# An output bias added to the residual on GpSimd in place of rank-two products on TensorE

**Trace summary.** How to read it: one execution, slowest core, us unless ns; L and a number is a source line. 1 busy time by engine, 2 the same in 40 slices (tenths; PEclk the granted TensorE clock), 3 DMA queues, 4 the chain that set the end, 5 groups by cost and what they waited for, 6 DMA issues and landing times.

```text
span 260.9 us, 3569 instructions; the slowest of 8 cores (256.5 to 260.9 us)
## 1 busy us (share of the span) xinstructions
PE 239.3 (92%) x1184; PEld 146.7 (56%) x1184; DVE 187.2 (72%) x256; ACT 146.8 (56%) x270; POOL 142.8 (55%) x159
## 2 busy tenths in 40 slices
PE   7989889999879899999998999999999999997981
PEld 7768668644325344335886888654543545475740
DVE  2479899978547989845696158967589898266852
ACT  3556641476368568561677343387675686507452
POOL 2099860749059777530078029039895867218333
PEclk9999999999979999999999999999999999998998
DMA  6997769970910130029449469771000000000004
GB/s 162 301 347 219 171 143 245 222 182 16 227 45 5 23 138 3 3 55 309 148 154 211 93 142 211 189 187 43 3 4 0 3 4 0 0 3 3 0 0 161
DMA packets 12122, 28.50 MB, mean 109 GB/s; under 512 B 4421, under 2 KB 4679, under 8 KB 11208
## 3 DMA queue, kind: packets, MB, share of 16 engines
q1 hardware_dynamic: 12104, 28.28, 40.9%
HBM read 14.44 MB, written 1.05 MB: 59 GB/s over the span
## 4 chain that ended last, share of the span: by engine, by line
PE 49%; DVE 14%; POOL 12%; DMA 10%; issue 7%; ACT 5%; SPq 1%; POOLq 0%; DVEq 0%; ACTq 0%
PE x L1240 9%; PE g L1357 8%; PE g L1220 7%; PE g L1200 6%; PE o_acc L1266 6%; DMA raw<-c_wv 4%; DMA raw<-c_wk 4%; PE x L1319 3%; PE s_acc L1282 3%; POOL acc L506 3%; DVE acc L979 2%; DMA prob<-xT 2%; POOL w_lo L456 2%; DVE acc L969 2%; POOL w_lo L575 2%
## 5 line engine op out<-in xcount | busy, mean ns | idle before, releaser
L922 DVE TENSOR_REDUCE neg_max<-x 128x2 f32<-128x1024 f32 x64 | 75.4, 1214 | 18.1 <-PE x L1240 17.9
L705 ACT ACTIVATE prob<-g 128x512 f32<-128x512 f32 x112 | 60.9, 596 | 31.3 <-PE g L1357 30.8
L1357 PE MATMUL g<-q_stack,k_stack 98*128 98x512 f32 x128 | 47.9, 443 | 4.9 <-ACT prob L705 3.1
L1357 PEld LDWEIGHTS g<-q_stack,k_stack 98*128 98x128 f32 x128 | 22.1, 190 | 40.9 <-ACT prob L705 24.7
L1240 PE MATMUL x<-k_stack,q_stack 96*128 96x512 f32 x128 | 39.0, 406 | 1.1 <-DMA q_stack<-o_lo 0.7
L506 POOL TENSOR_TENSOR acc<-prob 128x512 f32<-128x512 f32 x16 | 21.5, 1370 | 18.7 <-DMA q_stack<-prob 11.3
L1266 PE MATMUL o_acc<-prob,values 128*32 128x512 f32 x224 | 30.7, 620 | 0.2
L1240 PEld LDWEIGHTS x<-k_stack,q_stack 96*128 96x128 f32 x128 | 23.0, 189 | 9.3 <-DVE neg_max L922 2.9
L506 POOL TENSOR_TENSOR acc<-res,prob 128x512 f32<-128x512 f32 x16 | 21.4, 1366 | 10.6 <-PE s_acc L1282 5.7
L534 POOL TENSOR_TENSOR ln<-bn_mv,eps 128x1 f32<-128x1 f32 x12 | 3.1, 258 | 39.1 <-DVE bn_mv L1013 39.0
L518 POOL TENSOR_TENSOR acc<-acc,prob 128x512 f32<-128x512 f32 x18 | 24.0, 1356 | 0.3
(11 more groups left out here) (173 smaller groups left out, 451.6 us busy)
## 6 DMA issues: line engine op xcount, KB each, us to landing
k_stack<-prob SPq DMA_DIRECT2D x42, 128.0 KB, 2.4
q_stack<-o_hi SPq DMA_DIRECT2D x16, 128.0 KB, 4.9
q_stack<-acc SPq DMA_DIRECT2D x14, 128.0 KB, 2.3
prob<-xT SPq DMA_DIRECT2D x4, 256.0 KB, 5.9
prob<-a_wq SPq DMA_DIRECT2D x4, 256.0 KB, 9.0
acc<-rotary SPq DMA_DIRECT2D x2, 512.0 KB, 7.9
res<-rotary SPq DMA_DIRECT2D x2, 512.0 KB, 10.9
raw<-a_wv SPq DMA_DIRECT2D x1, 1024.0 KB, 8.4
```

Source lines behind the costliest of these rows:

```text
L705: act.activation(p_tile(layer, n)[:, c], G[i % NG][:, :], ACT.Exp, scale=SCALE).then_inc(g_evac, 1)
L922: dve.reduce_max(neg_max[:, a % 2, col:col + 2], X[n % NX][:, :].rearrange("p (t k) -> p t k", t=2), AX.X, negate=True).then_inc(x_done, 1)
L1357: pe.matmul(g_bank(("score", layer, n, c))[:, :], k_stack[0:98, slot, P * kt:P * kt + P], q_stack[0:98, slot, :], start=True, stop=True).t ...
```

**Timings so far.**

| what | before |
|---|---|
| median of 3 runs | 261.32 us (260.94 to 263.06) |
| the profiled execution's own time | 262.68 us |
| span of its slowest core (core 7) | 260.9 us |
| spans of all cores | 256.5 to 260.9 us |
| granted TensorE clock, all cores | 0.984 to 0.997 |
| PE busy | 239.3 us (92%), 1184 matmuls |
| DVE busy | 187.2 us (72%) |
| ACT busy | 146.8 us (56%) |
| POOL busy | 142.8 us (55%) |
| chain that ended last, by engine | PE 49%, DVE 14%, POOL 12%, DMA 10%, issue 7%, ACT 5% |
| chain that ended last, two transfers | raw<-c_wv 4%, raw<-c_wk 4% |

**Reference program.**

```python
def attention(x, Wq, bq, Wk, bk, Wv, bv, W0, b0):     # 16 heads of 32
    q, k, v = rope(x @ Wq + bq), rope(x @ Wk + bk), x @ Wv + bv
    p = softmax(q @ k.T / sqrt(32))                   # by head
    return (p @ v) @ W0 + b0

x = layernorm(x + attention(x, ...))                  # SELF
x = layernorm(x + cross_attention(x, ctx))            # CROSS, no biases
x = layernorm(x + ffn(x))                             # FFN
```

**Change tried.** The bias is read from memory as 128 equal rows into `o_raw`, ahead of the four loads of `x`, and GpSimd adds it to each quarter of `res` as that lands. VectorE waits for these sums. The row load, its split, the stack rows and the four bias matmuls are gone.

```diff
-        bias_ones = sb("bias_ones", [P, P], F32R)
@@ SyncE
-            sp.dma_start(o_raw[0:1, :], d["a_bo"]).then_inc(bo_in, 16)
...
-            sp.wait_ge(zeros_ready, 1)
-            sp.dma_start(bias_ones[98:100, :].bitcast(F32), inv_sum[0:2, 0:P]).then_inc(ones_rows, 16)
...
-            sp.wait_ge(bo_hi, 1)
-            sp.dma_start(q_stack[98:99, 0, :].bitcast(F32), inv_sum[0:1, :]).then_inc(bo_rows_in, 16)
-            sp.wait_ge(bo_lo, 1)
-            sp.dma_start(q_stack[99:100, 0, :].bitcast(F32), o_raw[0:1, :]).then_inc(bo_rows_in, 16)
...
             sp.wait_ge(acc_added, acc_count(NGRP - 1, 1, NC - 1))
+            sp.wait_ge(o_scaled, NGRP - 1)
+            sp.dma_start(o_raw[:, :], d["a_bo"]).then_inc(bo_in, 16)
             for t in range(QT):
                 sp.dma_start(res[:, t], d["x"][t]).then_inc(res_in[t], 16)
             load_raw("v1", d["c_wv"])
@@ GpSimd
-            pool.memset(bias_ones[:, :].bitcast(F32), 0.0).then_inc(zeros_ready, 1)
...
+            pool.wait_ge(bo_in, 16)
+            for t in range(QT):
+                pool.wait_ge(res_in[t], 16)
+                pool.tensor_tensor(res[:, t], res[:, t], o_raw[:, :], ALU.add).then_inc(bias_added, 1)
+
+                pool.wait_ge(bias_added, t + 1)
             ln_scalars(SELF, (0, 1))
@@ ScalarE
-                else:
-
-                    act.wait_ge(bo_rows_in, 32)
+                if q == NGRP:
+
+                    act.wait_ge(bias_added, QT)
                 act.activation(o_raw[:, :], O_ACC[:, :], ACT.Copy).then_inc(o_copied, 1)
...
-            act.wait_ge(bo_in, 16)
-            act.wait_ge(ones_rows, 32)
-            act.activation(inv_sum[0:1, :].bitcast(F32R), o_raw[0:1, :], ACT.Identity).then_inc(bo_hi, 1)
@@ VectorE
                 if layer == SELF:
-                    dve.wait_ge(res_in[t], 16)
+                    dve.wait_ge(bias_added, t + 1)
...
-            def low_bias(s):
-
-                if s == NC:
-                    dve.wait_ge(bo_hi, 1)
-                    dve.tensor_tensor(o_raw[0:1, :].bitcast(F32R), o_raw[0:1, :], inv_sum[0:1, :],
-                                      ALU.subtract).then_inc(bo_lo, 1)
-
-            lead(SELF, low_bias, 1)
+            lead(SELF, lambda s: None, 1)
@@ TensorE
-            def add_bias(t):
-
-                if t == 0:
-                    pe.wait_ge(bo_rows_in, 32)
-                    pe.wait_ge(ones_rows, 32)
-                pe.matmul(out_tile(SELF, t), bias_ones[96:100, :], q_stack[96:100, 0, :], start=False, stop=False)
...
-                        if group and layer == SELF:
-                            add_bias(t)
@@ host
-    d["f_bout"] = bass.AP(d["f_bout"].tensor, 0, [[0, P], [1, D]])
+    for name in ("a_bo", "f_bout"):
+        d[name] = bass.AP(d[name].tensor, 0, [[0, P], [1, D]])
```

More of the change, by code:

```diff
@@ L196, in decoder @@
         b_v_in = sem("b_v_in")
-        bo_hi, bo_lo, bo_rows_in, zeros_ready = sem("bo_hi"), sem("bo_lo"), sem("bo_rows_in"), sem("zeros_ready")
         q_raw_in = [sem(f"q_raw_in{i}") for i in range(KT)]
@@ L941, in take_sums @@
                     dve.wait_ge(o_split, q)
-                else:
-                    dve.wait_ge(bo_rows_in, 32)
                 dve.transpose(inv_sum[:, :], S_ACC[:, :]).then_inc(s_read, 1)
@@ L993, in output @@
                 if layer == SELF:
-                    dve.wait_ge(res_in[t], 16)
+                    dve.wait_ge(bias_added, t + 1)
                 if layer == FFN and t == 0:
-                    dve.wait_ge(bias_added, t + 1)
+                    dve.wait_ge(bias_added, QT + t + 1)
                 if n:
@@ L1413, in _ @@
             lead(SELF, 0, self_values)
-            pe.wait_ge(ones_rows, 32)
+            pe.wait_ge(ones_rows, 16)
             attention(SELF)
@@ L1477, in residual @@
             def residual(t):
-                pe.wait_ge(bias_added, t + 1)
+                pe.wait_ge(bias_added, QT + t + 1)
                 pe.matmul(out_tile(FFN, t), ident[:, :], res[:, t], start=True, stop=False)
```

**Predicted.** It took the chain of waits through c_wv, not TensorE, to bound the end of the first attention. 261.3 + 1.0 (bias load) - 0.0 (products) = 262.3 us; it predicted 262.2 us, range 260.3 to 264.2.

**After the run.** The edit cost 0.74% of the run time.

| what | before | after |
|---|---|---|
| median, same chip, 15 runs each | 262.37 us | 264.51 us |
| ratio, 95% interval | 1 | 1.0074 (1.0055 to 1.0094), 1.9 us slower |
| the profiled execution's own time | 262.68 us | 263.21 us |
| span of its slowest core | 260.9 us (core 7) | 261.4 us (core 0) |
| spans of all cores, mean | 258.3 us | 259.2 us |

One of the 15 executions before and four of the 15 after ran in a slower state, and the ratio leaves these out. The two profiled executions are only half a microsecond apart, so single spans are no measure here. The ratio is, and for the causes the same interval is compared on all eight cores.

The account below looks back on a forecast made before the run.

Parts of the forecast that it names:

- the starting figure: The time of the kernel before, 261.3 us, to which the forecast added its terms.
- The load delays c_wv by 0.8 to 1.2 us: End of first attention: the 256 KB bias load, ahead in c_wv's queue, takes 0.7 to 0.9 us; c_wv comes 0.8 to 1.2 later.
- The chain of waits does not run through TensorE: End of first attention: GpSimd's sums release SyncE's loads; c_wv lands 9.74 us after issue, then VectorE's split and additions follow.
- The four products give back nothing: TensorE after 108 us: four removed bias products, about 1.7 us in all, give back 0.0; TensorE only waits longer for c_wq.
- GpSimd's additions are free in the gap: Four additions, some 1.6 us each, 6.4 us in a 17.27 us gap, ready by about 127, before VectorE's need near 130.
- The operations taken from the start lay off the chain: Start of the kernel: the small operations and transfers removed there stood off the chain as well.

**Why the prediction had the direction right and the size wrong.**

The change made the kernel 0.74% slower (1.0055 to 1.0094), 264.5 us against 262.4; forecast were 262.2 us, with a range to 264.2. The main cause of the loss is the 256 KB load of the bias in front of x and c_wv, the weights that the rest of the stage waits for. With that load cut to one row, and all else of the change kept, the kernel was 0.47% faster than before; with the load alone added to the kernel before, its data read by nobody, it was 0.46% slower. Both ran on one chip, where they stand 2.4 us apart.

Of the 2.3 us between forecast and result 1.1 us lie in the starting figure, 261.3 us from 3 executions where 15 gave 262.4. The rest is the change itself: by the ratio it cost 1.9 us where 1.0 was forecast.

**The load delays c_wv by 0.8 to 1.2 us, 256 KB at 290 to 370 GB/s.** This is the step that failed: the term was mis-sized. From GpSimd's last sums of the first attention to the landing of c_wv it was 11.4 us for 10.0 on average over the cores, 1.5 us more: c_wv was issued 0.6 us later and took 0.9 us longer. The rate was taken from transfers of x and the weights (whose rows before also hold 270 and 244 GB/s), but the load of the bias was slower than they. At the head of the queue it landed 5.3 us after its issue on average, where before the first quarter of x, of the same size and in the same place, landed after 3.3 us. The start of the queue is thus not what makes it slow. It reads one row of 2 KB for all 128 partitions; that this source is the reason is likely, but no run isolates it.

**The chain of waits does not run through TensorE at the end of the first attention, but through c_wv.** This held on the two cores before where c_wv landed last, the slowest core among them (9.74 us after issue). On the other six, TensorE worked without a break, and the first addition to the residual came 14.7 us after the sums, whether c_wv had landed 8.4 us after them or 10.4. The chain of core 0 before (start us, us, what; L1339 is one of the four bias products):

```profile
114.47 0.86 PE o_acc L1266 x8
115.33 0.89 PE x L1319 x3
116.22 0.43 PE x L1339
116.65 2.95 PE x L1319 x12
119.60 2.73 PE g L1200 x12
...
122.36 0.60 ACT prob L632
...
124.16 0.70 DVE res L1005
```

So most cores had some slack, and the load had to use it up before it cost anything. After, the chain ran through c_wv on all eight.

**The cost falls on the cores that decide.** The prediction had one number for all. On the three cores where c_wv landed within 10.3 us of the sums, the queries began 28.4 us after them for 28.8 to 28.9 on the early cores before, a small gain. On the five late ones (11.8 to 12.8 us) they began 30.3 us after on average, for 29.0 on the five late ones before (10.4 to 11.7 us). These five are also the five with the longest spans (258.8 to 261.4 us, the early ones 256.4 to 257.8). The time is that of the slowest core, so it should go with the 1.3 us of the late ones and not with the 0.6 us of the mean; this is argued from one profiled execution of each.

**The four products give back nothing.** Right on the two cores where c_wv landed last before; on the other six they stood on the chain, as shown above. What they gave back there was hidden in the changed kernel by the later landing of c_wv: on core 0 TensorE now idles 2.03 us for a normalised tile. Taking only the products away made the kernel 0.41% faster, 1.1 us, on a chip whose granted clock fell to 0.81 of full speed between 122 and 139 us; there TensorE idled at most 0.27 us before the query products on four of the eight cores. The Trainium skill, "TensorE: Matmul & The Clock Gate", section "Seeing it yourself", tells of a limiter that puts a whole die to 13/16 of the clock; the 0.81 granted there agrees with it, though on the first chip all eight cores kept their full clock in the same stretch of the kernel before. The products were not taken away alone on a chip that kept its full clock. The changed kernel itself lost 0.30% on a chip with such a stretch and 0.74% on one without; that the clock makes the difference is not shown.

The forecast had the right sign partly by luck: two errors stood against each other, a load priced too low and products priced at nothing. Without the load, the rest of the change made the kernel 0.47% faster, if on a chip with the falls of the clock to 0.81.

**GpSimd's additions are free in the gap.** Right on the cores that decide: on core 0, 5.37 us of additions (1.34 us each, for 1.6 forecast) ended at 124.6 us, 3.8 us ahead of VectorE's need, and the kernel with a one-row load keeps them and is faster than before. They are free only in that gap. On two cores after where c_wv landed early, 4 and 6, they still ran when VectorE began to split it, and the split took 3.14 and 3.29 us for 2.50. With the load moved behind c_wv they ran beside most of that split, which went from 2.5 to 4.7 us, with the low part behind it from 0.7 to 1.8 us, and the kernel was 1.18% slower than before.

**The operations taken from the start lay off the chain.** They gave nothing that can be measured: the kernel with the one-row load, which has them gone, came to 0.9953 of before, and the one that only lacks the products to 0.9959.

A rival reason was that without the products c_wq is issued sooner (1.0 us behind c_wv for 3.1) and takes its rate. It fell: with c_wq held back to 3.5 us behind, c_wv took 10.1 us, no less.

Of the 1.9 us some 1.3 are seen on the late cores before the query products, and 0.35 behind them, which the prediction put at nothing. Those 0.35 us have nothing to do with the load, as the kernel with the load alone lacks them (told below, with SyncE's issues). The rest isn't told apart by single profiled executions.

**What to carry to other kernels.**

Price a load that is put in front of the transfer that the next stage waits for by its whole cost to that transfer's landing, on the cores where it lands latest. Follow the chain on every core and not only on the slowest: here six of eight had another one. Don't take a load's rate from loads of another pattern. And an addition that is moved to GpSimd is free only while VectorE isn't working on two operands in SBUF, as it does in the split of the weights: look at what runs beside it after every move of its trigger.

**What the runs showed of the hardware that was not expected.**

**The load of one row for all partitions was slow.** With it at the head of the burst the changed kernel's first slices ran at 92 to 200 GB/s, on core 0; with one row loaded in its place they read 116, 303 and 206, on core 6. In the four profiled executions with the 256 KB ahead of x, the first quarter of x landed 5.7 to 6.0 us after its issue on average over the cores, and in the four others 2.9 to 3.3 us.

**GpSimd and VectorE stretch each other.** Subtractions of two 128x512 tiles on VectorE took a mean of 686 ns alone and 1231 ns beside GpSimd's additions, which themselves went from 5.37 to 6.56 us for four. The Trainium skill, "SBUF — State Buffer", section "Who interferes with whom", says that a VectorE instruction with two inputs in SBUF contends with a GpSimd instruction that reads SBUF, the later one waiting for the earlier. The run with the load moved behind c_wv agrees.

**A few issues of SyncE moved, and cost 0.35 us of the lead into the second attention.** From the end of the query products to the transposes of the last stage it took 81.2 us in both kernels that have the bias products (before, and with the load alone), on average over the cores, and 81.4 to 81.6 us in five that lack them. (The sixth, with the load behind c_wv, took 82.3 us; the clock fell there on two cores.) On the slowest core after, the chain of waits runs through SyncE's issues from 155 to 166 us, where on the slowest core before it runs through TensorE. The timeline of SyncE shows what moved, first the kernel before, core 0 (start us, us, instructions):

```profile
153.50 3.17 SPq L305 DMA_DIRECT2D k_stack<-prob  x3
156.71 1.24 SPq L329 DMA_DIRECT2D q_stack<-acc  x2
...
159.95 0.59 SPq L329 DMA_DIRECT2D q_stack<-prob  x1
160.59 1.22 SPq L345 DMA_DIRECT2D q_stack<-neg_rows  x2
```

and then the changed kernel, core 0:

```profile
157.80 1.94 SPq L302 DMA_DIRECT2D k_stack<-prob  x3
159.78 2.51 SPq L326 DMA_DIRECT2D q_stack<-acc  x2
...
164.28 1.29 SPq L326 DMA_DIRECT2D q_stack<-prob  x1
165.62 1.22 SPq L342 DMA_DIRECT2D q_stack<-neg_rows  x2
```

Most issues here take some 0.6 us. Before, one of three took about 1.2 us more (3.17 us for three); after, three of them take 0.6 us more each, and the last stands just ahead of the rows of maxima that TensorE waits for. The kernel without the products has the same number of transfers ahead of that point as the one before and shows the new pattern, so the count in SyncE's queue isn't the cause. What is, stays open.

**A fall of the clock was free here.** On two of the eight cores after, the granted clock fell to half, the 1.2 GHz level, behind an idle stretch of TensorE of 2.03 and 2.05 us at about 137 us. The wait for the low parts that followed shrank to 0.39 us, from 1.19 us on cores without the fall, and the queries began 14.1 us after the first addition to the residual on these two cores as on the others. So the fall was paid out of a wait.
